# Per-head values blended by windowed tile products in place of folded value-output weights, roots on ScalarE, and another order of steps

## The diff under test

The order lists at the top of the diff belong to both versions of the kernel. The values are formed per head: `value` is two products of 512 columns with the value weights, `vcopy` brings them to memory, and a DMA (`shift`) makes a second copy that lies one window of 32 rows later. `blend` takes, for each pair of heads, window and head, one product of 32 x 64 values with 32 x 32 probabilities for the previous and one for the own window, 128 products in all, into four banks that the scores and the feed-forward part use too. `zcopy` is one copy of 128 x 1024, and `out` is one product per pair of heads, 8 in all. `xturn`, `xcopy`, `move`, `mix`, `vo` and `vocopy` go, and with them the second and third transpose of `flip`; the transpose that stays is twice as wide. The power of the norms becomes a square root on ScalarE, a reciprocal and three VectorE operations (a Newton step). The lists of steps are new, without `fill`, `pad` and `prime`. The value and output weights come in two loads per layer, `rk_pad`, `rk_rows` and `sel_rows_bf` are padded to 128 rows, and the even-odd reversal of the windows in the score and in the mask is gone.

```diff
             self.eng.wait_ge(sem, value)
 
 TENSOR_STEPS = [
-    ("pad", 1, 3), ("vo", 2, 2), ("pad", 2, 3), ("prime", 1, 0), ("xturn", 0, 2), ("hid", 0, 3), ("sums", 0, 1),
-    ("pad", 2, 3), ("pad", 1, 3), ("fill", 1, 1), ("nturn", 0, 1), ("pad", 3, 3), ("pad", 1, 3), ("vo", 3, 2),
-    ("down", 0, 3), ("pad", 3, 3), ("pad", 1, 3), ("fill", 3, 0), ("fill", 1, 1), ("project", 0, 0), ("vo", 0, 1),
-    ("mix", 0, 2), ("mix", 2, 2), ("nback", 0, 1), ("mix", 1, 2), ("mix", 3, 2), ("spread", 0, 1), ("pad", 2, 3),
-    ("project", 1, 0), ("score", 0, 1), ("out", 0, 2), ("project", 2, 0), ("mean", 0, 2),
-    ("pad", 1, 3), ("vo", 1, 1), ("var", 0, 2), ("fill", 1, 2), ("project", 3, 0), ("rows", 0, 2),
+    ("hid", 0, 3), ("project", 3, 1), ("value", 0, 1), ("down", 0, 3), ("sums", 0, 1), ("project", 1, 0),
+    ("nturn", 0, 1), ("blend", 0, 2), ("project", 0, 0), ("nback", 0, 1), ("out", 0, 2), ("spread", 0, 1),
+    ("mean", 0, 2), ("project", 2, 0), ("var", 0, 2), ("value", 1, 1), ("rows", 0, 2), ("score", 0, 1),
 ]
 VECTOR_STEPS = [
-    ("flip", 1, 3), ("new", 0, 4), ("split", 0, 2), ("split", 1, 2), ("split", 2, 2), ("split", 3, 2), ("sine", 0, 1),
-    ("keyed", 0, 2), ("cosine", 0, 1), ("sine", 1, 1), ("cosine", 1, 1), ("max", 0, 2), ("lower", 0, 2),
-    ("max", 1, 2), ("lower", 1, 2), ("psum", 0, 2), ("x1", 0, 3), ("inverse", 0, 2), ("sine", 2, 1), ("cosine", 2, 1),
-    ("veps", 0, 3), ("psum", 1, 2), ("gain", 0, 3), ("inverse", 1, 2), ("sine", 3, 1), ("cosine", 3, 1),
-    ("flip", 0, 2), ("gated", 0, 3), ("floor", 0, 1), ("gated", 1, 3), ("gated", 2, 3),
+    ("recip", 0, 2), ("newton", 0, 2), ("newton", 1, 2), ("newton", 2, 2), ("split", 0, 2), ("split", 1, 2),
+    ("split", 2, 2), ("split", 3, 2), ("cosine", 1, 1), ("cosine", 0, 1), ("x1", 0, 3), ("sine", 0, 1),
+    ("keyed", 0, 2), ("veps", 0, 3), ("sine", 2, 1), ("gain", 0, 3), ("cosine", 2, 1), ("max", 1, 2), ("max", 0, 2),
+    ("lower", 1, 2), ("lower", 0, 2), ("gated", 1, 3), ("gated", 0, 3), ("sine", 3, 1), ("gated", 2, 3),
+    ("cosine", 3, 1), ("psum", 1, 2), ("inverse", 1, 2), ("psum", 0, 2), ("inverse", 0, 2), ("new", 0, 3),
+    ("flip", 1, 2), ("flip", 0, 2), ("floor", 0, 1), ("sine", 1, 0),
 ]
 SCALAR_STEPS = [
-    ("zcopy", 2, 2), ("nrows", 0, 1), ("zcopy", 1, 2), ("square", 0, 0), ("zcopy", 3, 2), ("exp", 0, 1),
-    ("square", 1, 0), ("center", 0, 2), ("xsq", 0, 2), ("vocopy", 1, 1), ("exp", 1, 1), ("square", 2, 0),
-    ("bias", 0, 2), ("xcopy", 0, 1), ("square", 3, 0), ("vocopy", 2, 1), ("gelu", 0, 2), ("nevac", 0, 0),
-    ("gelu", 2, 2), ("gelu", 1, 2), ("move", 0, 1), ("move", 1, 1), ("vocopy", 3, 1), ("vocopy", 0, 0),
-    ("zcopy", 0, 1),
+    ("square", 3, 1), ("nevac", 0, 1), ("nroot", 0, 1), ("vcopy", 0, 1), ("zcopy", 0, 2), ("nrows", 0, 1),
+    ("square", 1, 0), ("center", 0, 2), ("xsq", 0, 2), ("square", 0, 0), ("vcopy", 1, 1), ("bias", 0, 2),
+    ("square", 2, 0), ("gelu", 1, 2), ("gelu", 0, 2), ("gelu", 2, 2), ("exp", 1, 1), ("exp", 0, 1),
 ]
 GPSIMD_STEPS = [
-    ("nroot", 1, 1), ("add", 3, 1), ("scale", 0, 1), ("scale", 1, 1), ("pnorm", 0, 1), ("power", 0, 2), ("add", 1, 0),
-    ("pnorm", 1, 1), ("add", 0, 0), ("add", 2, 0), ("nroot", 0, 0),
+    ("power", 0, 2), ("scale", 1, 1), ("scale", 0, 1), ("pnorm", 1, 1), ("pnorm", 0, 1), ("add", 1, 0),
+    ("add", 2, 0), ("add", 0, 0), ("add", 3, 0),
 ]
 SYNC_STEPS = [
-    ("swap", 2, 5), ("swap", 3, 5), ("swap", 0, 4), ("swap", 1, 4),
+    ("swap", 1, 1), ("swap", 3, 1), ("swap", 2, 1), ("shift", 0, 2), ("swap", 0, 0),
 ]
 
...
+                elif kind == "shift":
+
+                    sp.wait_ge(val_copied.sem, val_copied.all(u, range(2)))
+                    sp.wait_ge(blended.sem, blended.at(u - 2))
+                    sync.dma_start(val_late[WIN:, u % 2, :], val[0:P - WIN, u % 2, :]).then_inc(val_moved, 16)
+                    if tile:
+                        sp.wait_ge(val_copied.sem, val_copied.all(u - 1, range(2)))
+                        sync.dma_start(val_late[0:WIN, u % 2, :], val[P - WIN:, (u - 1) % 2, :]).then_inc(val_moved, 16)
...
-                elif kind == "nroot":
-
-                    pool.wait_ge(n_floored.sem, n_floored.at(u))
-                    if n == 0:
-                        pool.wait_ge(n_split.sem, n_split.at(u - 2, SPLIT - 1))
-                    heads = slice(HEADS * n, HEADS * (n + 1))
-                    nc.gpsimd.tensor_tensor(rnorm[:, u % 2, heads], n_x[:, u % 2, heads], minus_half[:, :], ALU.pow).then_inc(n_rooted.sem, 1)
...
-                elif kind == "xcopy":
-
-
-                    act.wait_ge(mixed.sem, mixed.at(u - 2, 3))
-                    act.wait_ge(x_turned.sem, x_turned.at(u))
-                    turned = ps_r[use_of("r", ("xturn", 0, u))[0] % 2][:, 0:2 * P].rearrange("p (a d) -> p a d", d=P)
-                    nc.scalar.activation(xtk[:, u % 2, :, :], turned, ACT.Copy).then_inc(x_copied.sem, 1)
+                elif kind == "vcopy":
+
+
+                    act.wait_ge(blended.sem, blended.at(u - 2))
+                    act.wait_ge(val_moved, moved_by(u - 1))
+                    act.wait_ge(valued.sem, valued.at(u, n))
+                    made = ps_r[use_of("r", ("value", n, u))[0] % 2]
+                    nc.scalar.activation(val[:, u % 2, 512 * n:512 * (n + 1)], made, ACT.Copy).then_inc(val_copied.sem, 1)
...
+                elif kind == "nroot":
+
+                    act.wait_ge(n_inverse.sem, n_inverse.at(u - 1))
+                    act.wait_ge(n_floored.sem, n_floored.at(u))
+                    nc.scalar.activation(n_root[:, :], n_x[:, u % 2, :], ACT.Sqrt, scale=ROOT_SCALE ** 2).then_inc(n_rooted.sem, 1)
...
-                elif kind == "move":
-
-                    act.wait_ge(flipped.sem, flipped.at(u, n))
-                    heads = slice(PAIRS * WIN * n, PAIRS * WIN * (n + 1))
-                    for w in range(4):
-                        to = w ^ 1
-                        ins = nc.scalar.activation(pt[WIN * to:WIN * (to + 1), w % 2, heads], pt_away[WIN * w:WIN * (w + 1), heads], ACT.Copy)
-                    ins.then_inc(moved.sem, 1)
                 elif kind == "zcopy":
                     act.wait_ge(attended.sem, attended.at(u - 2))
-                    act.wait_ge(mixed.sem, mixed.at(u, n))
-                    nc.scalar.activation(z[:, u % 2, :, WIN * n:WIN * (n + 1)], ps_z[n // 2].rearrange("p (h n) -> p h n", n=WIN), ACT.Copy).then_inc(z_copied.sem, 1)
-                elif kind == "vocopy" and tile == TT - 1 and layer + 1 < DEPTH:
-
-                    act.wait_ge(attended.sem, attended.at(u - TT))
-                    copy_vo(layer + 1, n, ps_n)
+                    act.wait_ge(blended.sem, blended.at(u))
+                    nc.scalar.activation(z[:, u % 2, :, lo:].rearrange("p c (w n) -> p w c n", n=WIN),
+                                         ps_blend[:, lo // WIN:, :].rearrange("p w (c n) -> p w c n", n=WIN), ACT.Copy).then_inc(z_copied.sem, 1)
...
+                elif kind == "recip":
+                    dve.wait_ge(n_rooted.sem, n_rooted.at(u))
+                    dve.wait_ge(n_refined.sem, n_refined.at(u - 1, 2))
+                    nc.vector.reciprocal(n_inv[:, :], n_root[:, :]).then_inc(n_inverse.sem, 1)
+                elif kind == "newton":
+
+                    dve.wait_ge(n_inverse.sem, n_inverse.at(u))
+                    if n == 0:
+                        dve.wait_ge(n_refined.sem, n_refined.at(u - 1, 2))
+                        nc.vector.tensor_tensor(n_sq[:, :], n_inv[:, :], n_inv[:, :], ALU.mult).then_inc(n_refined.sem, 1)
+                    elif n == 1:
+                        dve.wait_ge(n_refined.sem, n_refined.at(u, 0))
+                        nc.vector.scalar_tensor_tensor(out=n_sq[:, :], in0=n_sq[:, :], scalar=-0.5 * ROOT_SCALE ** 3, in1=n_x[:, u % 2, :],
+                                                       op0=ALU.mult, op1=ALU.mult).then_inc(n_refined.sem, 1)
+                    else:
+                        dve.wait_ge(n_refined.sem, n_refined.at(u, 1))
+                        dve.wait_ge(n_split.sem, n_split.at(u - 2, SPLIT - 1))
+                        dve.wait_ge(scaled.sem, scaled.all(u - 2, range(2)))
+                        nc.vector.scalar_tensor_tensor(out=rnorm[:, u % 2, :], in0=n_sq[:, :], scalar=1.5 * ROOT_SCALE, in1=n_inv[:, :],
+                                                       op0=ALU.add, op1=ALU.mult).then_inc(n_refined.sem, 1)
...
                 elif kind == "flip":
 
 
-                    dve.wait_ge(mixed.sem, mixed.at(u - 1, 3))
+                    dve.wait_ge(blended.sem, blended.at(u - 2))
                     dve.wait_ge(p_normed.sem, p_normed.at(u, n))
-                    heads = slice(PAIRS * WIN * n, PAIRS * WIN * (n + 1))
-                    nc.vector.transpose(pt_away[:, heads], probs[:, :, WIN:2 * WIN])
-                    nc.vector.transpose(pt[:, 0, heads], probs[:, :, 0:WIN])
-                    nc.vector.transpose(pt[:, 1, heads], probs[:, :, 0:WIN]).then_inc(flipped.sem, 1)
```

(102 more changed lines are left out.)

91 lines of the change are left out of this document (46 added, 45 removed).

## The program it belongs to

```python
def l2norm(t):
    return t / jnp.maximum(jnp.linalg.norm(t, axis=-1, keepdims=True), 1e-12)
...
def local_attention(q, k, v):
    ...
    mask = (it < jb) | (it > jb + w) | (jb == -1)
    sim = jnp.einsum('bhwie,bhwje->bhwij', bq, bk2) * QK_SCALE
    sim = jnp.where(mask, -jnp.finfo(sim.dtype).max, sim)
    attn = jax.nn.softmax(sim, -1)
    out = jnp.einsum('bhwij,bhwje->bhwie', attn, bv2)
    return out.reshape(b, h, n, d)
...
def attn_layer(x, Wqkv, qs, ksc, Wo):
    b, n, _ = x.shape
    qkv = x @ Wqkv
    q, k, v = jnp.split(qkv, 3, -1)
    ...
    q = l2norm(q) * qs
    k = l2norm(k) * ksc
    ...
    q = q * cos * scale + rotate_half(q) * sin * scale
    inv = 1.0 / scale
    k = k * cos * inv + rotate_half(k) * sin * inv
    out = local_attention(q, k, v)
    out = out.transpose(0, 2, 1, 3).reshape(b, n, INNER)
    return out @ Wo
...
for i in range(DEPTH):
    x = attn_layer(shift_tokens(x), Wqkv[i], q_scale[i], k_scale[i], Wo[i]) + x
    x = ffn_layer(shift_tokens(x), ln_g[i], ln_b[i], W1[i], b1[i], W2[i], b2[i]) + x
```

## Baseline

| | |
|---|---|
| time, median of 3 runs | 560.59 us (555.18, 560.59, 561.69) |
| the profiled execution: time, span of its slowest core | 556.84 us, 555.1 us |
| spans of the 8 cores | 547.7 to 555.1 us |
| granted TensorE clock, by core | 0.959 to 0.978 |
| TensorE matmul busy | 461.2 us (83%), 5798 instructions |
| TensorE weight load busy | 366.5 us (66%), 5799 |
| VectorE busy | 344.7 us (62%), 812 |
| ScalarE busy | 287.0 us (52%), 609 |
| GpSimd busy | 295.5 us (53%), 261 |

### Profiler output for the unedited kernel

How to read it: one execution, slowest core, us unless ns; L and a number is a source line. 1 busy time by engine, 2 the same in 40 slices (tenths; PEclk the granted TensorE clock), 3 DMA queues, 4 the chain that set the end, 5 groups by cost and what they waited for, 6 DMA issues and landing times. The chain is left out here.

```text
span 555.1 us, 14099 instructions; the slowest of 8 cores (547.7 to 555.1 us)
## 1 busy us (share of the span) xinstructions
PE 461.2 (83%) x5798; PEld 366.5 (66%) x5799; DVE 344.7 (62%) x812; ACT 287.0 (52%) x609; POOL 295.5 (53%) x261
## 2 busy tenths in 40 slices
PE   3998987669898798988879888898888888898783
PEld 2653356557687676867768776776767667686662
DVE  3688826567566775767566586755877558574304
ACT  2335542143666646576364656647566475663520
POOL 6001221776854758558484756848568485574101
PEclk9999999879998999999899899999999999897888
DMA  7700000711215112151121611216112111010000
GB/s 145 230 2 1 2 1 31 223 52 50 85 63 183 44 41 96 59 190 40 41 77 58 191 59 39 77 49 199 60 40 77 41 58 53 35 50 3 0 1 15
DMA packets 31549, 38.31 MB, mean 69 GB/s; under 512 B 4014, under 2 KB 20428, under 8 KB 30716
## 3 DMA queue, kind: packets, MB, share of 16 engines
q1 hardware_dynamic: 31484, 37.40, 21.3%
HBM read 18.32 MB, written 0.20 MB: 33 GB/s over the span
## 5 line engine op out<-in xcount | busy, mean ns | idle before, releaser
L508 POOL TENSOR_TENSOR rnorm<-n_x,minus_half 128x16 f32<-128x16 f32 x36 | 104.1, 2907 | 18.5 <-DVE n_x L786 18.4
L778 DVE TENSOR_TENSOR arena<-ps,rot_l 128x512 f32<-128x512 f32 (+1 forms) x144 | 86.2, 641 | 5.4 <-PE ps L1092 4.1
L497 POOL TENSOR_TENSOR prob<-prob,rnorm 128x512 f32<-128x512 f32 x36 | 37.7, 1047 | 96.9 <-DVE prob L808 96.9
L1092 PE MATMUL ps<-xs,w_qk_sb 128*128 128x128 f32 (+1 forms) x576 | 81.5, 286 | 4.5 <-ACT arena L575 4.2
L1092 PEld LDWEIGHTS ps<-xs,w_qk_sb 128*128 128x128 f32 x576 | 72.8, 198 | 10.3 <-issue 6.0
L885 PE MATMUL ps<-ident 128*128 128x128 f32 x464 | 76.6, 302 | 3.4 <-ACT arena L575 2.2
L1168 PE MATMUL ps<-arena,vo 128*128 128x128 f32 (+1 forms) x576 | 71.3, 283 | 4.6 <-issue 2.8
L1168 PEld LDWEIGHTS ps<-arena,vo 128*128 128x128 f32 x576 | 67.6, 196 | 7.6 <-ACT arena L605 3.6
L885 PEld LDWEIGHTS ps<-ident 128*128 128x128 f32 x464 | 63.8, 206 | 10.4 <-issue 5.1
L575 ACT ACTIVATE arena<-ps 128x512 f32<-128x512 f32 (+1 forms) x72 | 40.5, 562 | 51.7 <-DVE arena L778 51.2
L600 ACT ACTIVATE pt<-pt_away 32x256 f32<-32x256 f32 x144 | 59.6, 414 | 2.2
(11 more groups left out here) (143 smaller groups left out, 764.6 us busy)
## 6 DMA issues: line engine op xcount, KB each, us to landing
arena<-arena SPq DMA_DIRECT2D x144, 128.0 KB, 2.1
w_qk_sb<-in_dram SPq DMA_DIRECT2D x6, 1024.0 KB, 6.8
w_vt_sb<-in_dram SPq DMA_DIRECT2D x6, 512.0 KB, 5.5
w_o_sb<-in_dram SPq DMA_DIRECT2D x6, 512.0 KB, 6.8
w_sb<-in_dram SPq DMA_DIRECT2D x6, 341.0 KB
rot<-in_dram SPq DMA_DIRECT2D x1, 768.0 KB, 7.3
w_sb<-in_dram SPq DMA_DIRECT2D x6, 128.0 KB
arena<-in_dram SPq DMA_DIRECT2D x1, 512.0 KB, 5.0
```

Of the source, the lines that this page charges most:

```text
L497: nc.gpsimd.tensor_tensor(probs, probs, each_head(by), ALU.mult).then_inc(scaled.sem, 1)
L508: nc.gpsimd.tensor_tensor(rnorm[:, u % 2, heads], n_x[:, u % 2, heads], minus_half[:, :], ALU.pow).then_inc(n_rooted.sem, 1)
L778: nc.vector.tensor_tensor(t12[:, n, part, :].rearrange("p (c n) -> p c n", n=P)[:, :, key:], ps_r[use_of("r", ("project", n, u))[0] % 2].r ...
L1092: ins = nc.tensor.matmul(ps_r[at % 2][:, P * j + key:P * (j + 1)], w_qk_sb[:, layer % 2, 4 * n + j, :], xs[:, WIN + P * tile + key:WIN + P ...
```

## On the chip

New time over old: 1.198, so slower.

| | before | after |
|---|---|---|
| time, median (4 runs each) | 560.62 us | 671.9 us |
| ratio, with its 95% interval | | 1.198 (1.187 to 1.209) |
| profiled execution: span of its slowest core | 555.1 us | 669.7 us |
| granted TensorE clock, by core | 0.959 to 0.978 | 0.780 to 0.804 |

The change makes the kernel 20% slower. One of the four runs after was slow on one die (679.7 us); the ratio goes by the others. The lines of the page that answer to the table of before are these: busy time by engine, the granted TensorE clock in tenths over 40 slices, and the instruction queue (packets, MB, share).

A forecast was written before the change was run, and what follows sets the result against it. TensorE was taken to bound the steady part: a unit of about 23 us falls to 21.5, a gain of 1.3 or so, times 18 units 23 us; shorter fill and drain add, a lower clock subtracts: 535 us, range 510 to 560.

The forecast's parts named there:

- TensorE bounds the kernel: Steady part: a unit repeats after about 23 us and TensorE has few gaps in it.
- The sum of TensorE's work per unit: TensorE, per unit: 9.6 us removed, value products 2.1 and blend about 4 added; work falls about 3.4 to some 19.5.
- that for the new x: Projection opening a unit waits for new x, on VectorE behind both softmax sums: about 7 us against 5.6 of TensorE work.
- The output product at 2.1 us: TensorE, per unit: the 16 output products take about 4.2 us, of which 2.1 are removed.
- A lower granted clock without the fills takes some back: TensorE clock after the fills go: expected to take back some of the gain, with no size given.
- the strongest way to the other side: Blend 6 us or more, clock 0.9: unit 23.6 us or more, kernel about 572; slower by over 2% had chance 0.17.
- their 1.9 us per unit: TensorE, per unit: seven fills take 1.9 us, counted among the work removed.
- The blend at "about 4" us: TensorE, per unit: 256 short instructions added, 3 us at the score's rate, 6 at half of it, taken as about 4.
- The rate of the score: TensorE: the score runs 128 short instructions in 1.46 us; the blend's 3 us was taken from this rate.
- About 7 us from the score to the new x, against 5.6 us of TensorE work: Chain of max twice, lower, scale, exp, sums, new: about 7 us, beside 5.6 us of TensorE work.
- 5.6 and 14.5: TensorE work per unit: 5.6 us from score to new x, then 14.5 us to the next score.
- The roots: the saving: Off TensorE: two GpSimd powers (5.8 us) give way to a root, a 1.28 us table load and four small VectorE operations.

## Afterwards

### Why the prediction was wrong

The prediction was 535 us, with a range of 510 to 560 and a chance of 0.17 for slower; the kernel takes 671.9 us against 560.6.

**The main cause.** The largest single part is the place of one DMA in SyncE's order. The copy of the values, shifted by one window, stands behind swaps that wait for a late product of VectorE. So in 17 of 18 units it is issued 7.8 to 11.0 us after its data are ready, and TensorE starts the blend only when it lands. With this step moved two places forward and nothing else changed, the kernel took 616.3 us: 56 of the 111 us. With the copy left out altogether (and the values of the previous window with it) it took 612.6 us, so the transfer itself is free once it is early. The second part is the number of instructions in the blend. With half the instructions and as many columns (the sum over the two windows left out), on top of the moved copy, the kernel took 588.3 us, 28 us less, and TensorE's gaps in the blend, for which the profile names no releaser, went from 42.7 to 2.5 us. About 32 us stay open.

**"TensorE bounds the kernel": near the truth for before, wrong for after.** TensorE has no matmul in work for 94 of 555 us before and for 204 of 670 after. The sum of TensorE's work per unit was taken as the size of the new pass, with one wait added, that for the new x. The copy did not occur in the sum at all, neither its transfer nor the queue it stands in, though the diff showed both. This is the step that failed first and cost most. The waits that end as the copy lands sum to 73.3 us (the profile's list names the copy for 45.9 of them). Moving it gave back 56 us of time. In the profiles TensorE's idle time fell from 203.7 to 158.6 us, less than these waits, as the gaps inside the blend grew from 21.5 to 42.7 us; its busy time fell from 466.0 to 450.9 us with the same instructions, as the granted clock rose from about 0.79 to 0.85.

**The output product at 2.1 us, the projection at 1.06: right in instructions, wrong in rate.** The blend and the work behind it ran in part at the clock's lower level. Six stretches of one pass (us, busy us of PE, PEld, DVE, ACT and POOL, granted clock, DMA) show it:

```profile
276.00:282.00 6.00, 1.27 (x9) 1.03 (x9) 4.55 (x14) 1.51 (x2) 2.27 (x3) 0.79 0.83 279
282.00:285.00 3.00, 2.39 (x177) 2.42 (x180) 0.00 (x0) 0.60 (x1) 2.32 (x3) 0.50 0.03 5
285.00:288.00 3.00, 1.67 (x102) 1.50 (x92) 0.00 (x0) 0.00 (x0) 0.00 (x0) 0.50 0.00 0
288.00:291.00 3.00, 3.00 (x18) 2.94 (x15) 0.69 (x1) 1.76 (x3) 0.00 (x0) 0.50 0.02 5
291.00:294.00 3.00, 2.83 (x21) 2.67 (x20) 0.36 (x2) 0.00 (x0) 0.00 (x0) 0.64 0.00 0
294.00:297.00 3.00, 1.63 (x13) 1.57 (x14) 2.94 (x7) 1.04 (x3) 0.00 (x0) 1.00 0.01 3
```

In the wait from 276 to 282 TensorE was busy 1.27 us of 6. The whole blend and the projection behind it then ran at a granted clock of 0.50, which is 1.2 of 2.4 GHz, and only behind the projection and most of the output product was it at 1.00. The output product took 3.4 us for the 2.1 of the sum, and each projection in this stretch 2.0 for 1.06. The Trainium skill, in "TensorE: Matmul & The Clock Gate", section "HAM oscillation — how this bites in real kernels", describes a loop in which each wait for a DMA sends the array back to the slow rate, so that every burst starts cold; the trace agrees: 12 of the 18 blends of the changed kernel have a granted clock of 0.50 from start to end, and 11 of these 12 come right behind the wait for the copy. On core 2 the mean clock was 0.780, so with two levels it spent (1 - 0.780) / 0.5, 44% of the span, at the lower one; before it was 8% (0.962 on core 0).

**"A lower granted clock without the fills takes some back": the mechanism was right, the size was not.** No figure was put on it in the sum, and the strongest way to the other side stopped at a clock of 0.9 and 572 us. The kernel before with its fills, pads and primes taken out, and nothing else, took 614.9 us at a clock of 0.81 to 0.83: they are worth 55 us there. So the prediction booked their 1.9 us per unit as a gain where it was a price paid for more. What their absence costs in the changed kernel stays open: 55 us is their worth in the old one, and such products in the new one gave back little. With 14 such products ahead of the blend and the copy still late, the changed kernel took 676.0 us: in the pass read, the clock was full at the start of the blend and at half again behind it. With 10 of them in two other waits and the copy ahead, it went from 616.3 to 608.1 us.

**The blend at "about 4" us: too small, for a reason the sum did not have.** While instructions are there it is as fast as hoped: with the copy moved ahead, 192 of its matmuls took 2.13 us at the full clock and 3.58 at half of it. At these rates 256 take 2.8 and 4.8 us, and in the changed kernel most blends ran at half. On top, with 256 matmuls and as many weight loads TensorE stood inside each such blend, for 1.1 to 1.8 us at a time, about when a packet of 16 KB comes in on the instruction queue. The blends of 256 took 5.2 to 7.7 us in the changed kernel and 4.8 to 9.6 with the copy moved ahead. The rate of the score was taken from a burst of 128, which hardly had such a gap (0.8 us in all 18 units of before).

**"About 7 us from the score to the new x, against 5.6 us of TensorE work": right in kind, short by about 1.7 us in the pass read.** With the copy moved ahead, one score ended at 357.89 and the projection began at 366.57, 8.7 us. The exponentials stand behind the three gelus and a table load of 1.28 us, and the square that the sums need stands behind the exponentials. TensorE waited 26.5 us ahead of the down projection and 14.1 ahead of the sums in the changed kernel, 2.3 us per unit; before, the first of these waits was 9.5 us in all. The prediction's sums around this also don't quite close: it puts TensorE's work at 19.5 us per unit and then at 5.6 and 14.5, which is 20.1, and 23 less 21.5 is 1.5 and not 1.3. That is less than 15 us over the 18 units, small beside the 137 us between its 535 and the measured time.

**The roots: the saving did not show.** The changed kernel with only the roots back as powers on GpSimd took 671.3 us, as much as the 671.9 with the new ones: behind the late copy either is hidden. With the copy moved ahead and half the blend's instructions, the powers cost 11 us (588.3 to 599.2), so there the new roots are worth that, against powers at that one place of GpSimd's order.

**What stays open.** From 588.3 us to the 556.5 of before, measured beside it, 32 us are not assigned. In the profiles TensorE is busy 36.5 us less there than before (424.7 against 461.2) and idle 67.3 us more (161.2 against 93.9), so what is left shows as more waits and not as more work. Putting the roots back on GpSimd there gave 599.2 us, and fills on top 603.8 us. The waits of TensorE in the run of 588.3 us (38.1 us for the split of the roots, 25.9 for the gated products, 13.5 for the squares) and its clock of 0.853 to 0.885 suggest that the new orders leave it short of work in several places, each too small to remove alone. That is argued and not shown; no run with the old order around the softmax was made.

### What to carry to other kernels

Where a change adds a DMA, ask first which steps stand ahead of it on the engine that issues it and what the latest of them waits for; here the distance from data ready to issue cost 56 us, and the transfer time nothing once the issue was early. A wait that the profile puts under "issue" can still end with a DMA: compare the time at which the copy lands with the time at which the waiting engine starts. When TensorE's work is cut in a kernel whose clock is near full, price the clock too, from a run or from a stretch of the profile at the lower level, and do not count fills as idle work. Count instructions as well as columns: here a burst of some 500 short instructions ran dry in most units, where one of 256 hardly did.

### What the runs showed of the hardware

- TensorE stops in a long burst of short products, about when a 16 KB packet comes in on the instruction queue: for 1.5 to 3.7 us at a time with the copy moved ahead, for 0.5 to 1.8 us in the changed kernel. With the copy moved ahead the gaps were 42.7 us with 128 products per blend and 2.5 us with 64. The bytes of that queue go with TensorE's instructions: 1.18 MB for 18246 matmuls and weight loads in the changed kernel, 0.75 MB for 11597 before, 0.90 MB for 14022 with half the products. That is about 64 bytes each by estimate, so one packet holds about 256, half of a blend. That TensorE waits for the packet itself is the likely reading; the runs show the coincidence and that fewer instructions remove the gaps.
- VectorE's steps with two inputs of 128 x 32 elements take 0.19 us alone and up to 1.29 us while GpSimd adds two tiles of 128 x 512 (1.27 us). The Trainium skill, in "SBUF — State Buffer", section "SBUF: two separate sides", says that VectorE with two inputs from memory and GpSimd share a pair of ports that one of them holds for its whole instruction. The trace agrees with that for this pair. In the kernel before, the splits of the roots took 0.174 to 0.189 us in all 18 units, next to GpSimd's power of 2.9 us, so not every GpSimd instruction blocks them.
- The clock did not come back during the blend: it was 0.50 from 282 to 288, with TensorE busy 4.1 of 6 us, and 1.00 again only behind the projection and the output product.
